# Statistics of the next normalization taken tile by tile, and a residual addition moved to GpSimd, in a four-layer decoder

**Trace summary.** How to read it: one execution, slowest core, us unless ns; L and a number is a source line. 1 busy time by engine, 2 the same in 40 slices (tenths; PEclk the granted TensorE clock), 3 DMA queues, 4 the chain that set the end, 5 groups by cost and what they waited for, 6 DMA issues and landing times. The chain is left out here.

```text
span 2505.9 us, 38032 instructions
## 1 busy us (share of the span) xinstructions
PE 2146.2 (86%) x12870; PEld 1498.8 (60%) x12870; DVE 1755.1 (70%) x3678; ACT 1224.1 (49%) x2525; POOL 1198.4 (48%) x1368
## 2 busy tenths in 40 slices
PE   6998759674899987576999999999999976879697
PEld 3666548454688865364666666666666645558554
DVE  5778658555588874666777778677766764469498
ACT  6887536222466653142454544444444433444465
POOL 5331028001599960016776667667666600014298
PEclk8999869865899998677999999999999987889799
DMA  1000024000566720012244433333433331000273
GB/s 48 2 2 2 7 61 105 7 6 20 119 154 150 157 60 19 1 54 50 69 82 96 88 97 89 86 92 81 99 91 77 75 76 39 1 1 1 54 173 94
DMA packets 62985, 161.92 MB, mean 65 GB/s; under 512 B 7563, under 2 KB 18572, under 8 KB 55001
## 3 DMA queue, kind: packets, MB, share of 16 engines
q1 hardware_dynamic: 62792, 159.50, 27.8%
HBM read 156.46 MB, written 3.01 MB: 64 GB/s over the span
## 5 line engine op out<-in xcount | busy, mean ns | idle before, releaser
L2252 PE MATMUL bank<-l2h_og,l2h_wo 128*128 128x512 f32 x512 | 260.4, 593 | 2.0 <-DVE LNT L2513 1.6
L1107 POOL TENSOR_TENSOR l1m_hid_lo<-l1m_hid,l1m_hid_hi 128x512 fp32r<-128x512 f32 x136 | 221.9, 1650 | 61.4 <-ACT l1m_hid_hi L1084 60.8
L2362 ACT ACTIVATE l2h_pr<-twin,l2h_nmx 128x512 f32<-128x512 f32 x256 | 176.0, 688 | 152.1 <-PE bank L2241 105.2
L2354 ACT ACTIVATE l2h_prT<-bank 128x512 f32<-128x512 f32 x256 | 151.6, 592 | 195.5 <-PE bank L2241 195.5
L2516 DVE TENSOR_REDUCE l2h_nmx<-twin 128x2 f32<-128x1024 f32 x128 | 156.2, 1220 | 91.1 <-PE twin L2230 91.0
L2591 POOL TENSOR_TENSOR l2h_vs<-l2h_vg 128x256 f32<-128x256 f32 x256 | 192.9, 754 | 20.3 <-DVE l2h_vg L2489 20.3
L2489 DVE TENSOR_TENSOR l2h_vg<-bank,l2h_gv 128x512 f32<-128x512 f32 x256 | 175.1, 684 | 34.4 <-POOL l2h_vs L2591 20.9
L2501 DVE TENSOR_TENSOR l2h_og<-bank,l2h_gt 128x512 f32<-128x512 f32 x256 | 173.3, 680 | 5.3 <-PE bank L2252 2.7
L1980 POOL TENSOR_TENSOR l3x_pr<-l3x_pr,l3x_rs 128x1232 f32<-128x1232 f32 x16 | 35.9, 2249 | 277.3 <-DVE l3x_rs L2001 277.3
L2586 POOL TENSOR_TENSOR l2h_plain<-l2h_plain,l2h_rotated 128x512 f32<-128x512 f32 x64 | 82.5, 1288 | 171.2 <-DVE l2h_rotated L2482 171.2
L2241 PE MATMUL bank<-ident,l2h_pr 128*128 128x128 f32 x1024 | 160.8, 279 | 0.0
(11 more groups left out here) (644 smaller groups left out, 5969.6 us busy)
## 6 DMA issues: line engine op xcount, KB each, us to landing
l2h_gt<-l2m_gate_rows SPq DMA_DIRECT2D x128, 512.0 KB, 7.4
l1m_c<-l1m_weights SPq DMA_DIRECT2D x64, 512.0 KB, 6.5
l3m_c<-l3m_weights SPq DMA_DIRECT2D x32, 512.0 KB, 6.4
l0m_c<-l0m_weights SPq DMA_DIRECT2D x16, 512.0 KB, 6.5
l1m_w<-in_l1m_pairs SPq DMA_DIRECT2D x32, 192.0 KB, 6.4
l2h_fresh<-in_l2m_wqkv SPq DMA_DIRECT2D x8, 768.0 KB, 5.1
l2h_wo<-in_l2m_wo SPq DMA_DIRECT2D x8, 512.0 KB, 3.8
l0m_w<-in_l0m_pairs SPq DMA_DIRECT2D x8, 192.0 KB, 4.8
```

Of the source, the lines that this page charges most:

```text
L1107: nc.gpsimd.tensor_tensor(hid_lo[:, at, :], hid[:, (n + PRE) % 4, :], hid_hi[:, at, :], ALU.subtract)\
L2252: nc.tensor.matmul(ybank[:, :], wo[s][:, e, :], og[:, e % 4, :], start=(e == 0), stop=(e == E - 1))\
L2354: nc.scalar.activation(prT[:, j // 2 % 2, h, :, j % 2 * P:(j % 2 + 1) * P], tbank[:, :].rearrange("p (c q) -> p c q", c=TPB), ACT.Copy).th ...
L2362: nc.scalar.activation(pr[:, h, :], sbank[:, h, :], ACT.Exp, bias=nmx[:, k % 2, h:h + 1], accum_out=rs[:, g % 2, t, h:h + 1]).then_inc(exp ...
```

**Old kernel.**

| | before |
|---|---|
| time, median of 3 runs (lowest, highest) | 2507.43 us (2503.74, 2509.92) |
| profiled execution: time, span | 2507.67 us, 2505.9 us |
| PE busy (TensorE matmuls) | 2146.2 us, 86% |
| DVE busy (VectorE) | 1755.1 us, 70% |
| ACT busy (ScalarE) | 1224.1 us, 49% |
| POOL busy (GpSimd) | 1198.4 us, 48% |
| granted TensorE clock, mean | 0.909 |

**Reference program.**

```python
def _layernorm(x, axis=-1, eps=1e-05):
    m = jnp.mean(x, axis=axis, keepdims=True)
    v = jnp.var(x, axis=axis, keepdims=True)
    return (x - m) / jnp.sqrt(v + eps)

x = x + _L0_xattn_ref(ctx_1024, ctx_1024, _layernorm(x, axis=-1), ...)
x = x + _L0_ffn_ref(_layernorm(x, axis=-1), ...)
...
x = x + _L2_xattn_ref(_layernorm(x, axis=-1), ctx_1024, mask_BxS2_bk0, ...)
x = x + _L2_ffn_ref(_layernorm(x, axis=-1), ...)      # attention with experts, H=16, E=8, K=2
x = x + _L3_attn_ref(_layernorm(x, axis=-1), ...)
x = x + _L3_xattn_ref(_layernorm(x, axis=-1), ctx_1024, ctx_1024, ...)
x = x + _L3_ffn_ref(_layernorm(x, axis=-1), ...)

# a context attention, the one of layer 3
    q = (query @ w_q).reshape(B, Q, HEADS, HEAD_DIM).transpose(0, 2, 1, 3)
    k = (key @ w_k).reshape(B, Kl, HEADS, HEAD_DIM).transpose(0, 2, 1, 3)
    v = (value @ w_v).reshape(B, Kl, HEADS, HEAD_DIM).transpose(0, 2, 1, 3)
    attn = jax.nn.softmax(jnp.einsum('bhqd,bhkd->bhqk', q, k) * scale, axis=-1)
    out = jnp.einsum('bhqk,bhkd->bhqd', attn, v)
    return out.transpose(0, 2, 1, 3).reshape(B, Q, HEADS * HEAD_DIM) @ w_o
```

**Modification.** In the context attentions VectorE takes the statistics of a tile when it has added the next one, and aggregates them when it has added the one after that; the last two are finished behind the loop. The waits are for the addition and for the statistics of a tile before. In the closing block of the expert attention GpSimd does the four additions, with a semaphore for each, and VectorE keeps the statistics.

```diff
--- before.py
+++ after.py
@@ -64,6 +64,26 @@
         out = nc.vector.bn_aggr(T.ln_mv[:, t, :], T.ln_stats[:, t, :])
     T.ln_known += tiles
     return out
+
+
+class Trailing:
+
+    def __init__(self, nc, T, dve, src):
+        self.nc, self.T, self.dve, self.src = nc, T, dve, src
+        self.step = {}
+
+    def counted(self, ins, t):
+        self.T.dve_steps += 1
+        ins.then_inc(self.T.dve_step, 1)
+        self.step[t] = self.T.dve_steps
+
+    def stats(self, t):
+        self.counted(self.nc.vector.bn_stats(self.T.ln_stats[:, t, :], self.src[:, t, :]), t)
+
+    def aggregate(self, t):
+        self.dve.wait_ge(self.T.dve_step, self.step[t])
+        self.nc.vector.bn_aggr(self.T.ln_mv[:, t, :], self.T.ln_stats[:, t, :])
+        self.T.ln_known.append(t)
 
 
 def batch_tiles(b):
@@ -759,6 +779,8 @@
                         return nc.vector.tensor_scalar(to, frm, scale, None, ALU.mult)
                     return nc.vector.tensor_scalar(to, frm, scale, bias, ALU.mult, ALU.add)
 
+                trailing = Trailing(nc, T, dve, T.X[:, :, :])
+
                 def rotate(b, n):
 
                     kind, part = divmod(n, 2)
@@ -812,10 +834,16 @@
                         dve.wait_ge(pv_done, j + 1)
                         xt = T.X[:, tile, :]
                         nc.vector.tensor_tensor(xt, xt, obank[tile % 2][:, 0:D], ALU.add).then_inc(added, 1)
-                        if tile % TPB == TPB - 1:
-                            dve.wait_ge(added, tile + 1)
-                            token_stats(nc, T, link, T.X[:, :, :], batch_tiles(tile // TPB))
+                        if tile >= 2:
+                            trailing.aggregate(tile - 2)
+                        if tile >= 1:
+                            dve.wait_ge(added, tile)
+                            trailing.stats(tile - 1)
                     read(pieces_at(i))
+                trailing.aggregate(NT - 2)
+                dve.wait_ge(added, NT)
+                trailing.stats(NT - 1)
+                trailing.aggregate(NT - 1)
 
 
 
@@ -2004,9 +2033,15 @@
                         dve.wait_ge(pv_done, j + 1)
                         x = T.X[:, j, :]
                         nc.vector.tensor_tensor(x, x, obank[j % 2][:, 0:D], ALU.add).then_inc(added, 1)
-                        if j % TPB == TPB - 1:
-                            dve.wait_ge(added, j + 1)
-                            token_stats(nc, T, link, T.X[:, :, :], batch_tiles(j // TPB))
+                        if j >= 2:
+                            trailing.aggregate(j - 2)
+                        if j >= 1:
+                            dve.wait_ge(added, j)
+                            trailing.stats(j - 1)
+                trailing.aggregate(NT - 2)
+                dve.wait_ge(added, NT)
+                trailing.stats(NT - 1)
+                trailing.aggregate(NT - 1)
 
 
 def l3_attentions(nc, T, A):
@@ -2680,9 +2715,14 @@
             def _(dve):
                 link = chain(T, dve)
                 for b in range(B):
+                    dve.wait_ge(T.summed, b + 1)
+                    token_stats(nc, T, link, T.X[:, :, :], batch_tiles(b))
+
+            @block.gpsimd
+            def _(pool):
+                for b in range(B):
                     ts = slice(b * TPB, (b + 1) * TPB)
-                    link(nc.vector.tensor_tensor(T.X[:, ts, :], T.X[:, ts, :], T.LNX[:, ts, :], ALU.add))
-                    token_stats(nc, T, link, T.X[:, :, :], batch_tiles(b))
+                    nc.gpsimd.tensor_tensor(T.X[:, ts, :], T.X[:, ts, :], T.LNX[:, ts, :], ALU.add).then_inc(T.summed, 1)
 
 
 
@@ -2709,9 +2749,9 @@
         T.twin = ctx.enter_context(nc.psum_tensor("twin", [P, 2, 512], F32))
         single = [ctx.enter_context(nc.psum_tensor(f"bank{i}", [P, 512], F32)) for i in range(6)]
         T.bank = single[0:2] + [T.twin[:, 0, :], T.twin[:, 1, :]] + single[2:6]
-        T.dve_step, T.ln_var, T.ln_std, T.ln_scaled, T.ln_even, T.ln_odd, T.ln_affine, T.ln_turned, inputs, stored = (
+        T.summed, T.dve_step, T.ln_var, T.ln_std, T.ln_scaled, T.ln_even, T.ln_odd, T.ln_affine, T.ln_turned, inputs, stored = (
             ctx.enter_context(nc.semaphore(n))
-            for n in ("dve_step", "ln_var", "ln_std", "ln_scaled", "ln_even", "ln_odd", "ln_affine", "ln_turned", "inputs", "stored"))
+            for n in ("summed", "dve_step", "ln_var", "ln_std", "ln_scaled", "ln_even", "ln_odd", "ln_affine", "ln_turned", "inputs", "stored"))
         with nc.Block() as block:
             @block.sync
             def _(sp):
```

**Forecast.** Time was taken as set by VectorE and a loop from it over the other engines, not TensorE alone. Savings of 2 to 3, 1 and 1 us made 4 to 5 us, giving 2503.2 us, range 2498.5 to 2509.

**Outcome.** The kernel needs nearly the same time, 0.45% less.

| | before | after |
|---|---|---|
| time, median (lowest, highest) | 2506.64 us (2500.78, 2707.77) | 2494.52 us (2488.25, 2507.13) |
| ratio to before, 95% interval | 1 | 0.9955 [0.9943, 0.9967] |
| profiled execution: time, span | 2507.67, 2505.9 us | 2500.72, 2498.9 us |
| granted TensorE clock of it | 0.909 | 0.908 |

The account below looks back on a forecast made before the run.

Parts of the forecast that it names:

- inner bursts: Three context attentions: each of 9 bursts of 1.25 us gives back 0.2 us, up to 0.5 more; 2 to 3 us.
- ends of stages: Last burst of each context attention, before the next normalization: 0.35 us saved, three times, 1 us.
- closing block: End of the expert attention: additions on GpSimd hide earlier statistics; 8.0 us becomes 6.9 us, 1 us less.
- rival on the slower side: Evened loop granted 1.2 GHz throughout: up to 26 us more on TensorE, half exposed gives 2516 us; chance of slower 0.06.

**Why the prediction was wrong.**

**Main cause of the measured outcome.** The 12 us are two things of about equal size. At an equal granted TensorE clock (the mean over the execution, as a share of 2.4 GHz) the change saves an estimated 5.7 us, which is waiting. The rest, 6.4 us, goes with a higher mean clock: 0.914 over the executions of the changed kernel, and 0.908 to 0.910 over those of the kernel before (three groups of 20 to 31 executions, timed beside its variants). In every variant that was timed the execution's time follows its mean clock; one slope fitted to all of them is 15 us less for 0.01 more. Read off that line at a clock of 0.911, the kernel before takes 2504.9 us and the changed one 2499.2 us. From 0.0036 to 0.0056 more clock is worth 5.5 to 8.6 us by the slope, which is the missing part. The split is an estimate from this fit: with the slopes fitted to one kernel at a time, 10 to 18 us, the part at equal clock would be 4 to 8 us. The shorter stages don't raise the mean by themselves: taking 5.7 us out of stages at 0.68 lifts it by an estimated 0.0005.

**The sum of the saved work: about right, a little low.** The prediction added 2 to 3 us from the inner bursts, 1 us from the three ends of stages and 1 us from the closing block, 4 to 5 us in all. At equal clock the estimate from the executions is 5.7 us. The parts changed one at a time give, by the same line, 2.0 us (layer 0 stage), 2.1 (layer 2 stage), 1.7 (layer 3 stage) and 1.2 (closing addition), each with a standard error of 0.6 to 0.8 us. Term by term, in the traces:

- Inner bursts. In the second context attention a tile with a burst behind it took 4.08 us from scores to scores and takes 3.03 us now, and the tiles that had no idle time in front of them went from 2.74 to 3.02 us. So one burst gives back 1.05 us and the single pieces take 0.28 us (the size forecast) on each tile where nothing hides them: 0.2 us net for four such tiles, and more where there is idle time. 0.2 to 0.7 us per burst, net, were forecast. The layer 0 stage went from 40.95 to 38.99 us, its end included; in the four traces with it changed it took 38.97 to 40.42 us, in the six others 40.95 to 41.05 us.
- Ends of stages. From the last addition of layer 3's context attention to the next normalization 1.91 us became 1.47 us, 0.44 us against 0.35 expected.
- Closing block. 8.0 us became 6.55 us; 6.9 were expected. The four additions took 4.92 us on GpSimd, 1.23 us each instead of the 1.29 us of the row that was used, and VectorE's statistics beside them kept their 0.87 to 0.88 us. The Trainium skill warns in "Perfetto Trace Analysis", section "Optimizing Scalar/DVE Operations", that GpSimd and VectorE share an SBUF read port, so moving work from one to the other may not help; here these rows show no slowing of either.

**The step that failed: the clock had no term in the sum.** The prediction took the granted clock as unchanged and used it only for a rival on the slower side (the evened loop granted 1.2 GHz throughout, 2516 us). It moved the other way. The place where that can be shown is the context attention of layer 0. With its statistics taken tile by tile, VectorE no longer holds up the loop for 1.25 us after every fourth tile, and TensorE's matmuls come closer together at the end of the stage. In the ten microseconds from 314 to 324 us it runs 31 matmuls and is busy 7.62 us, against 25 and 6.44 us before. The rows for that, before, after, and the last ten microseconds of the stage in the kernel with only this stage changed:

```profile
314.00:324.00 10.00, 6.44 (x25) 5.21 (x25) 8.11 (x48) 3.59 (x11) 1.50 (x5) 0.52 0.00 0
```

```profile
314.00:324.00 10.00, 7.62 (x31) 6.13 (x30) 9.11 (x55) 4.09 (x14) 1.88 (x6) 0.58 0.00 0
```

```profile
312.32:322.32 10.00, 6.04 (x30) 4.65 (x30) 8.89 (x54) 3.91 (x13) 1.70 (x6) 0.79 0.00 0
```

In the last of them the clock is higher (0.79), each matmul is shorter, and TensorE is busy for less time than before. So it is the number of matmuls (30 or 31 against 25) that is common to the changed stage, not the busy share. The idle time of TensorE between this stage and the next one's first transposes is shorter as well, 3.49 us where it was 3.93 us; before, and with only this stage changed:

```profile
326.16 1.94 PE L139 MATMUL bank<-ident,LNX 128*128 128x128 f32 x8 [3.93 <-ACT LNX L148]
```

```profile
324.30 1.94 PE L159 MATMUL bank<-ident,LNX 128*128 128x128 f32 x8 [3.49 <-ACT LNX L168]
```

Right behind this, in the next stage, whose code is untouched, the 32 router matmuls ran in 6.98 us in all six traces with the old stage, at a clock of 0.50 in each, and in 4.43 to 5.11 us in the four traces with the new one, at 0.82 to 0.70. That stage took 128.3 to 129.4 us in the first six traces and 126.3 to 127.3 us in the others. Both stages together took 169.2 to 170.5 us with the old one and 165.3 to 166.8 us with the new one. So the edit in a stage of 41 us paid about 2 us in the stage itself and about 2 us more in the next one. The Trainium skill has the mechanism in "TensorE: Matmul & The Clock Gate", section "What's actually happening": "the default state is throttled, and activity releases the throttle". The traces agree in that the higher clock follows the stage end with more matmuls and the shorter idle time, and comes during or just behind the 16 transposes. That the edit brings the higher clock here rests on ten traces without an exception. Which of the two effects does it, the fuller end or the shorter idle time, is not shown, since no run changed one without the other.

Runs of parts fit this. With the layer 0 stage changed alone the kernel took 0.9981 of before [0.9970, 0.9991], with that and the closing addition 0.9972 [0.9960, 0.9984]. With everything changed but the layer 0 stage it took 0.9977 [0.9963, 0.9992], and its clock was only 0.001 above that of before. The intervals of the first and the third overlap; they don't by themselves say how much of the gain is this stage's.

**What the two traces suggested, and what was false in it.** The trace of the changed kernel shows the second context attention 9 us shorter (115.84 to 106.88 us), which looks like the whole gain. With this stage alone changed the kernel was 0.9981 of before [0.9965, 0.9997], and with everything else changed and this stage as before 0.9953 [0.9935, 0.9970], as fast as the whole change. In six traces in which this stage is unchanged it took 110.7 to 110.8 us three times and 115.5 to 115.8 us three times, at clocks of 0.72 and of 0.67 to 0.68 where read. With the stage changed it took 105.70, 106.88 and 112.49 us in three traces. The kernel before happened to be profiled in the long form.

**Range and chances.** The range of 2498.5 to 2509 us allowed for the saved work being off by its own size. At the mean clock of the kernel before, 0.9095, it would have held the changed kernel (2501.5 us by the fitted line); it left no room below for a higher one. The chance given to a gain over 0.3% was 0.13: with a clock term of even 3 us on either side that is too little, since the forecast of 4.2 us stood only 3.3 us from the bound of 7.5.

**What stays open.** The layer 0 stage accounts for about 0.002 of the 0.004 to 0.006 of clock. The rest was not pinned to a stage, and why it rises there is open. The closing addition alone went with 0.002 more clock and the layer 2 stage alone with 0.002 more, at uncertainties of 0.001; the layer 3 stage alone went with 0.003 less. The changed layer 2 stage was on average 4.8 us shorter in its three traces than in the six without the change, more than the 2 us that its executions give at equal clock; with lengths that spread by 5 to 7 us, three traces can't say whether that is chance. Whether single tiles in the layer 2 stage win by shorter bursts or by the missing pauses was tried (groups of four, one tile late, 0.9983 [0.9964, 1.0002]), and the result can't tell.

**What to carry to other kernels.**

When a stage runs with TensorE idle a third of the time and its clock between the two levels (0.67 to 0.68 here), an edit that closes gaps in its loop may be paid twice, by the gap and by the clock at the start of the next stage, as in layer 0 here. Give the clock a term of its own in the sum; in this kernel it was as large as the saved work, and it can have either sign. Before a difference between two traces is put down to an edit, look at a stage that the edit doesn't touch: where its granted clock differs between the traces, its length can differ by as much as the effect looked for. Splitting four operations of 0.87 and 0.38 us into single ones helps where they delayed a loop over several engines, and costs 0.28 us a tile where the engine had no idle time.

**What the runs showed of the hardware that was not expected.**

The same code takes different times in different executions, and the granted clock goes with it: the attention of layer 3 took 113.59 us at 0.80, 112.74 at 0.84, 111.64 at 0.85, 107.48 at 0.90 and 104.63 at 0.92. Over the whole kernel this moved single executions of the changed kernel from 2488 us (mean clock 0.915 to 0.918) to 2507 us (0.906). The Trainium skill says in the same section of "TensorE: Matmul & The Clock Gate" that the slow start differs between runs of one kernel; here the runs show such differences in the middle of a kernel too, and 19 us from the fastest to the slowest execution of the changed kernel.
